# A twelve-stage decoder kernel: row-half scores in a cross attention, gain products on GpSimd in a feed-forward stage, and reordered work in six stages

**Profiler page.** The page is one execution under the profiler, slowest core; times in us unless marked ns, Lnnn a source line. Parts: engine busy times, 40 slices in busy tenths (PEclk is TensorE's granted clock), DMA queues, the critical chain, the costliest instruction groups (busy, mean ns, idle before and its releaser), DMA issues. The chain is left out here.

```text
span 3636.7 us, 54875 instructions
## 1 busy us (share of the span) xinstructions
PE 3035.0 (83%) x16888; PEld 2215.2 (61%) x16888; DVE 2529.9 (70%) x8002; ACT 1882.7 (52%) x5735; POOL 474.5 (13%) x589
## 2 busy tenths in 40 slices
PE   7986564979999999775599855699999999998566
PEld 5663332756777778552277632377777777776354
DVE  4657776248888887668855489667767776765664
ACT  4556775115655555456422234466666666664332
POOL 0003111001111110221111100111111111111000
PEclk9996555989999999885699876799999999997687
DMA  1004556000000000101100131000000000000011
GB/s 62 1 1 99 109 108 160 12 15 1 1 1 1 1 1 1 44 33 24 40 1 1 48 119 29 24 1 1 1 1 1 1 1 1 1 1 36 9 21 41
DMA packets 192416, 96.22 MB, mean 26 GB/s; under 512 B 186112, under 2 KB 190336, under 8 KB 190464
## 3 DMA queue, kind: packets, MB, share of 16 engines
q1 hardware_dynamic: 192128, 92.73, 10.3%
HBM read 44.47 MB, written 2.10 MB: 13 GB/s over the span
## 5 line engine op out<-in xcount | busy, mean ns | idle before, releaser
L336 PE MATMUL ps<-s_weights_b,s_XT 128*128 128x512 f32 (+1 forms) x640 | 301.7, 602 | 17.8 <-ACT s_XT L749 7.1
L2292 ACT ACTIVATE L3A_probs<-L3A_masked,L3A_negmax 128x128 f32<-128x128 f32 (+1 forms) x512 | 233.1, 467 | 89.9 <-DVE L3A_negmax L2343 89.8
L2262 PE MATMUL ps<-s_weights_b,L3A_OT 128*128 128x256 f32 x1024 | 263.1, 380 | 0.0
L2215 POOL TENSOR_TENSOR L3A_rstd<-L3A_ve,s_mhalf 128x4 f32<-128x4 f32 x144 | 145.2, 1009 | 822.0 <-DVE L3A_ve L2175 822.0
L2343 DVE CUSTOM_DVE_ANT_0 L3A_masked<-ps,L3A_hidden,L3A_negrstd 128x128 f32<-128x128 f32 (+1 forms) x512 | 192.5, 414 | 86.2 <-PE ps L2234 75.2
L336 PE MATMUL ps<-s_weights_b,s_Xc 128*128 128x512 f32 x512 | 240.9, 593 | 0.0
L869 ACT ACTIVATE L0X_pf<-ps,L0X_bias,L0X_qscale 128x512 int16<-128x512 f32 x256 | 196.6, 784 | 79.0 <-DVE L0X_bias L902 78.6
L2140 ACT ACTIVATE s_oT<-ps 128x128 bf16<-128x128 f32 x576 | 151.8, 278 | 141.4 <-PE ps L336 140.6
L2199 DVE TENSOR_TENSOR L3A_rot<-ps,L3A_G 128x512 f32<-128x512 f32 x144 | 99.6, 692 | 177.6 <-ACT s_oT L2140 131.9
L899 DVE TENSOR_REDUCE L0X_negmax<-ps 128x2 f32<-128x1024 f32 x128 | 156.1, 1219 | 62.5 <-PE ps L813 61.6
L336 PEld LDWEIGHTS ps<-s_weights_b,s_XT 128*128 128x128 f32 x640 | 123.3, 211 | 102.5 <-issue 71.4
(11 more groups left out here) (524 smaller groups left out, 8301.6 us busy)
## 6 DMA issues: line engine op xcount, KB each, us to landing
s_weights_b<-w_L3A SPq DMA_DIRECT2D x1, 9984.0 KB, 26.9
s_weights_b<-w_L1A SPq DMA_DIRECT2D x1, 7936.0 KB, 21.2
s_weights_a<-w_L2F SPq DMA_DIRECT2D x1, 4224.0 KB, 13.4
s_weights_b<-w_L1F SPq DMA_DIRECT2D x1, 3840.0 KB, 11.8
s_weights_b<-w_L3F SPq DMA_DIRECT2D x1, 3136.0 KB, 11.4
s_weights_a<-w_L2A SPq DMA_DIRECT2D x1, 2898.0 KB, 10.8
s_weights_a<-w_L0F SPq DMA_DIRECT2D x1, 2176.0 KB, 10.1
s_X<-x SPq DMA_DIRECT2D x1, 2048.0 KB, 8.4
```

The lines of the kernel that those rows point to most:

```text
L336: last = pe.matmul(out, lhs(k), rhs(k), start=(k == 0), stop=(k == n - 1))
L2215: p.tensor_tensor(rstd[:, j, 4 * slot(g):4 * slot(g) + 4], src[:, j, :], c.mhalf[:, 0:4], ALU.pow).then_inc(pow_ready, 1)
L2262: last = pe.matmul(c.bank(3)[:, j * DM:(j + 1) * DM], OT[:, u % 4, j * P:(j + 1) * P], w["wo"][:, h, :], start=(h == 0 and j == 0), stop=( ...
L2292: last = a.activation(pr[:, u % 4, cols], ms[:, u % 2, cols], ACT.Exp, bias=nmx[:, h, j:j + 1], scale=-1.0, accum_out=sm[:, h, j:j + 1])
```

**Old kernel.**

| what | us |
|---|---|
| device time, median of 2 runs | 3632.88 |
| the profiled execution | 3638.49 |
| span of its core | 3636.7 |

**Task.**

```python
# L0 attention: causal softmax attention, 16 heads of 16
# L0 and L1 cross attention, 16 heads of 16; _qdq rounds to 8-bit levels and back
q = _qdq(x) @ _qdq(wq).T + bq          # L1; L0 quantizes q, k and the probabilities
attn = softmax(einsum('bnhd,bmhd->bhnm', q, k) / sqrt(Dh))
out = _qdq(einsum('bhnm,bmhd->bnhd', attn, v)) @ _qdq(wp).T + bp
# L1 feed-forward: ternary weights, 8-bit activations, RMS norms with gains g1, g2, g3
h = silu(linear_bit(x, w1, g1)) * linear_bit(x, w2, g2)      # 1024 wide
out = linear_bit(h, w3, g3)
# L2 attention: chunked linear attention, then attn * rsqrt(mean(attn**2)) * rms_w @ Wo
# L3 feed-forward: as L1 without gains, with a Walsh-Hadamard transform before w_down
out = h_bitlinear(silu(bitlinear(x, w_gate)) * bitlinear(x, w_up), w_down)
```

**Change tried.** L1X: each score matmul is cut into two that use 64 rows and 256 columns each, for even and odd halves of the heads, in two PSUM banks; four of them are issued together, and the probabilities have four buffers for two. Its setup is reordered, and part of it moved from DVE to ACT and POOL.

```diff
-                def scores(u):
-
-                    b, j, ch = u // U, u // KC % TT, u % KC
-                    if b and u % U == 0:
+                def scores(p):
+
+                    b, j = p // TT, p % TT
+                    if b and j == 0:
                         pe.wait_ge(q_ready, KC * b)
                         pe.wait_ge(kd_ready, b)
-                    if u >= 2:
-                        pe.wait_ge(diff_ready, u - 1)
-                    pe.matmul(c.bank(4 + u % 2), qT[:, b % 2, ch, j * P:(j + 1) * P], kd[:, b % 2, ch].rearrange("p h m -> p (h m)"),
-                              start=True, stop=True).then_inc(scores_made, 1)
+                    if p:
+                        pe.wait_ge(diff_ready, KC * p)
+                    for ch in range(KC):
+                        for x in range(2):
+                            r = slice(x * HALF, (x + 1) * HALF)
+                            last = pe.matmul(c.bank(4 + x)[:, ch * WIDE:(ch + 1) * WIDE], qT[r, b % 2, ch, j * P:(j + 1) * P],
+                                             kd[r, b % 2, ch].rearrange("p h m -> p (h m)"), start=True, stop=True)
+                    last.then_inc(scores_made, KC)
 
                 def turn(u):
...
                 scores(0)
                 for u in range((NS + 2) * U):
                     b, r = u // U, u % U
-                    if u + 1 < NS * U:
-                        scores(u + 1)
+                    if u % 2 and u + 1 < NS * U:
+                        scores((u + 1) // KC)
...
                 def differences(u):
                     eng.wait_ge(scores_made, u + 1)
-                    s_ = c.bank(4 + u % 2).rearrange("p (h m) -> p h m", h=HC)
-                    v(eng.tensor_reduce(mx[:, u % U, :], s_, AX.X, ALU.max))
-                    if u >= 2:
-                        eng.wait_ge(turned, u - 1)
-                    v(eng.tensor_tensor(pr[:, u % 2, :].rearrange("p (h m) -> p h m", h=HC), s_, spread(mx[:, u % U, :], CTX),
-                                        ALU.subtract), diff_ready, free=True)
+                    s_ = c.ps[:, 4:6, u % 2 * WIDE:(u % 2 + 1) * WIDE].rearrange("p x (h m) -> p x h m", m=CTX)
+                    m_ = mx[:, u % U, :].rearrange("p (x h) -> p x h", x=2)
+                    v(eng.tensor_reduce(m_, s_, AX.X, ALU.max))
+                    if u >= 4:
+                        eng.wait_ge(turned, u - 3)
+                    v(eng.tensor_tensor(pr[:, u % 4, :].rearrange("p (x h m) -> p x h m", x=2, m=CTX), s_,
...
@@ -1757,28 +1786,28 @@
             def _(eng):
                 v = Counted(eng, S.vec_step)
                 eng.wait_ge(S.loaded, 16)
...
                     v(eng.tensor_scalar(Vall[:, 0:SEQS, :, 2 * DH + u], c.ones[:, 0:SEQS * PAIRS].rearrange("p (s g) -> p s g", s=SEQS),
-                                        w["um"][:, u:u + 1], None, ALU.mult), free=True)
-                eng.wait_ge(kv_made, 1)
-                for ch in range(KC):
-                    v(eng.tensor_scalar(kT[:, ch, 0:SEQS, :], c.bank(ch).rearrange("p (s m) -> p s m", s=SEQS),
-                                        w["bk"][:, ch:ch + 1], None, ALU.add))
-                for s_ in range(SEQS):
-                    eng.wait_ge(kv_made, 2 + s_ // 2)
-                    t_ = tmp[:, s_ % 2, :]
-                    v(eng.tensor_tensor(t_, c.bank(2 + s_ // 2)[:, (s_ % 2) * DM:(s_ % 2 + 1) * DM], w["bv"], ALU.add))
-                    for u in range(2):
-                        v(eng.tensor_scalar(Vall[:, s_, :, u * DH:(u + 1) * DH],
-                                            t_.rearrange("p (g u d) -> p g u d", u=2, d=DH)[:, :, u, :], w["um"][:, u:u + 1], None,
-                                            ALU.mult))
-                v(eng.memset(c.On[:], 0.0))
-                v(eng.tensor_scalar(bqs[:], w["bq"], DH ** -0.5, None, ALU.mult), bqs_ready, free=True)
-                row_scales(v, xs, c.X[:, TT:2 * TT, :], x_scaled)
+                                        w["um"][:, u:u + 1], None, ALU.mult), ones_ready, free=True)
+                eng.wait_ge(xq_ready, TT)
+                row_scales(v, xs, c.X[:, 2 * TT:3 * TT, :], x1_scaled)
+                for p in range(SEQS // 2):
+                    eng.wait_ge(kv_made, 2 + p)
+                    if p >= 2:
+                        eng.wait_ge(v_masked, 2 * (p - 1))
+                    v(eng.tensor_tensor(biased[p % 2][:], c.bank(2 + p).rearrange("p (s d) -> p s d", s=2), over(w["bv"], 2),
+                                        ALU.add), v_biased)
 
             @block.tensor
             def _(pe):
...
+                    context_values(p)
 
             @block.scalar
             def _(a):
...
-                act_xq(a, 0, 0)
                 S.act_xT(a)
+
+                def mask_values(p):
+                    a.wait_ge(v_biased, p + 1)
+                    for u in range(2):
+                        a.activation(Vall[:, 2 * p:2 * p + 2].rearrange("p s g c -> p (s g) c")[:, :, u * DH:(u + 1) * DH],
+                                     biased[p % 2][:].rearrange("p t (g u d) -> p (t g) u d", u=2, d=DH)[:, :, u, :], ACT.Copy,
+                                     scale=w["um"][:, u:u + 1]).then_inc(v_masked, 1)
+
+                mask_values(0)
                 a.wait_ge(bqs_ready, 1)
                 act_q(a, 0)
+                for p in range(1, SEQS // 2):
+                    mask_values(p)
 
...
```

```diff
                 def transform(t):
 
-                    pe.wait_ge(uT_ready, t + 1)
-                    for ch in range(FCH // 2):
-                        two = c.bank(5 + ch // 2)[:, (ch % 2) * 2 * P:(ch % 2 + 1) * 2 * P]
-                        pe.matmul(two, uT[:, ch, :], hx[:, 0:2 * P], start=True, stop=False)
-                        last = pe.matmul(two, uT[:, ch + FCH // 2, :], hx[:, P:3 * P], start=False, stop=True)
+                    for ch in range(FCH):
+                        if ch % 4 == 0:
+                            pe.wait_ge(uT_ready, 2 * t + ch // 4 + 1)
+                        last = pe.matmul(c.bank(5 + ch // 4)[:, (ch % 4) * P:(ch % 4 + 1) * P], uT[:, ch, :], w["h128"],
+                                         start=True, stop=True)
                     last.then_inc(had_made, 1)
 
                 def down(t):
+                    if hadamard and s < NT:
+                        turn_inputs(s)
                     if hadamard and 2 <= s < NT + 2:
                         transform(s - 2)
                     if s >= LAG:
                         down(s - LAG)
-                    if s < NT:
+                    if not hadamard and s < NT:
                         turn_inputs(s)
 
             @block.scalar
...
-                    last = XQ - 1
                     if norms:
-                        if t:
-                            eng.wait_ge(xround_ready, t)
-                        for q in range(XQ):
-                            v(eng.tensor_tensor(qx[:, q, :], row(t), w["g1" if q == 0 else "g2"], ALU.mult), free=q < last)
-                        v(eng.tensor_reduce(am[:, t, 0:XQ], qx[:], AX.X, ALU.max, apply_absolute_value=True))
...
                 def across_chunks(t):
 
-                    src, dst = h[:, t % HB, :], hb[:]
-                    for s in (1, 2):
+                    src, dst = h[:, t % HB, :], hb[:, t % 2, :]
+                    for s in (1, 2, 4):
                         a_, b_ = (y.rearrange("p (g two x) -> p g two x", two=2, x=s * P) for y in (src, dst))
                         v(eng.tensor_tensor(b_[:, :, 0, :], a_[:, :, 0, :], a_[:, :, 1, :], ALU.add), free=True)
                         v(eng.tensor_tensor(b_[:, :, 1, :], a_[:, :, 0, :], a_[:, :, 1, :], ALU.subtract),
-                          u_ready if s == 2 else None)
+                          u_ready if s == 4 else None)
                         src, dst = dst, src
 
                 def hidden_mean(t):
+                def gain_input(t):
+                    if t >= 2:
+                        g.wait_ge(xround_ready, t - 1)
+                    g.tensor_tensor(qx[:, t % 2, 0, :], row(t), w["g1"], ALU.mult)
+                    g.tensor_tensor(qx[:, t % 2, 1, :], row(t), w["g2"], ALU.mult).then_inc(qx_ready, 1)
+
...
                     if norms and s + 1 < NT:
                         power(s + 1, 0, xmean_ready, xrr_ready)
+                    if norms and s + 2 < NT:
+                        gain_input(s + 2)
```

```diff
-                for u in range(TT):
-                    last = project(pe, c.bank(6)[:, u:u + 1], lambda k: sq[:, k, u * P:(u + 1) * P],
-                                   lambda k: c.ones[:, 0:1], PCH)
-                last.then_inc(S.y_made, 1)
+            project(pe, c.bank(0)[:, j * DM:(j + 1) * DM], lambda k: OT[:, k, j * P:(j + 1) * P], lambda k: w["wo"][:, k, :], PCH)
+
+        def pe_squares(pe, t=0):
+
+            pe.wait_ge(sq_added, t + 1)
+            for u in range(TT):
```

(116 more changed lines are left out.)

92 lines of the change are left out of this document (56 added, 36 removed).

**Forecast.** Each stage was given its own limit (the cycle through PE, then DVE, in L3F; DVE in L1F; PE in L2A) and the savings summed by stage: 3633 - 89 = 3544 us, range 3505 to 3592 us.

**Outcome.** Faster: a run takes 2.9% less time than it did.

The kernel takes 3528.27 us (median of 2 runs, 3527.24 to 3529.31) against 3632.88 us before: ratio 0.9712, 95% interval 0.967 to 0.9754, so 2.9% faster. The span of the profiled execution fell from 3636.7 to 3527.5 us, by 109.2 us; the profiled execution of before ran 5.6 us above the median of its kernel and that of after 1.0 us, hence the larger difference of the spans. In what follows lengths of stages are taken between the times at which SP issues the loads of the weights, and they add up to the spans.

What follows compares the result with a forecast made beforehand.

Steps and rivals of the forecast that it cites:

- L3F, forecast -23: L3F: halved matmul columns in the cycle, 22 us more DVE work; of 46 us left, half expected as PE's clock may fall.
- L0X, forecast -10: L0X: a better order of work saves 10 us, an estimate, since no row prices a better order.
- L1X, forecast -19: L1X: row halves side by side save 8 us in the loop; in the setup, earlier scaling of first rows saves 11 us.
- its worst case: POOL slows DVE, lower clock doubles PE's part of L3F's cycle, L1X's shared score banks add waits: together about 3650 us.
- L1F, forecast -11: L1F, bound by DVE: the products with the gains, 12.1 us, go to POOL, saving 11 us.
- L2A, forecast -12: L2A, bound by PE: a quarter of 144 one-column matmul records stay; 12 us saved, a little given back to POOL's additions.
- L0A, forecast -6: L0A: a better order of work saves 6 us, an estimate, since no row prices it.
- Start and stores, forecast -8: Kernel's start and end: the early start and the stores within L3F save 8 us of the serial load and store.

**Why the prediction was right in its total and wrong in its largest terms.**

The kernel was forecast at 3544 us, range 3505 to 3592 us, faster by over 2%; it took 3528.27 us, 2.9% faster. The main cause is the shorter transform in L3F: L3X and L3F, without the end of the kernel, gave 54.3 us. With the transform of before put back alone (two butterfly levels, 256 columns, one copy) L3X and L3F together took 307.5 us in place of 256.4, and DVE waited 75.5 us for PE again, where it had waited 4.3 us. Second is L0X with 31.5 us: with ACT's side steps put back to their old slots alone, it took 343.2 us in place of 312.2. Against them L1X lost 24.4 us.

- **L3F, forecast -23, measured -54.3 us.** The mechanism was right: fewer columns in the cycle of turning, copying, transform, maximum and rounding, after which DVE is the limit. The forecast took DVE's wait of 67.9 us before the maximum less 22 us of new work, 46 us, and kept "only half, since PE's clock may fall with less work". That halving is the step that failed most in size. The low clock was already in that cycle before: in most tiles the transform ran in part at the 1.2 GHz level, and a step from tile to tile then took 13.0 to 14.6 us, with 11.6 us at the full clock. Once DVE was the limit, the low clock (0.54 while the transform runs) cost nothing that shows, as the steps were even at 10.2 us in the middle of the stage. And the 46 us themselves were too few, since DVE waited less before the gating as well: the wait before the maximum fell by 63.6 us and that before the gating from 15.0 to 4.0 us, while DVE's busy time rose by 19.4 us, 55.2 us in all. A part that the forecast left out, the copy of the turned rows in two halves, was worth 13.9 us when it was undone alone; the place of the inputs' transpose was worth 4.2 us.
- **L0X, forecast -10, measured -31.5 us.** The forecast put down an estimate, since "no row prices a better order". The trace of before had such a row: PE's score matmuls waited 35.5 us for ACT's copy of the turned q, a copy that stood in ACT's list behind exponentials which it did not need. With ACT's side steps back in their old slots the wait came back, 35.1 us, and the gain was gone. With DVE's side step made whole again alone, L0X took only 3.4 us more, about the 3.3 us by which the same code varied; the lead on ACT is the cause.
- **L1X, forecast -19, measured +24.4 us.** The setup did what was said, 10.9 us for 11. The step that failed is "row halves that run side by side should halve the scores, but DVE and ACT soon limit, so -8 us in the loop". They do run side by side: the scores of two units, eight records of 256 columns over 64 rows, took 1.13 us at the full clock, where those of one unit before, two records of 512 columns over 128 rows, took 1.02 to 1.13 us. The Trainium skill, TensorE: Matmul & The Clock Gate, Part 3 (Packing small matmuls — row/col tiling), says that matmuls in different row groups run concurrently; that agrees with these rows. But scores of a pair need both banks free, so PE, in its fixed order, waited for DVE's second difference before work that was ready. The loop took 171.3 us in place of 136.0, at a granted clock of 0.74 in place of 0.90. With full rows in alternating banks it took 135.9 us, and with the halves kept and only moved behind the turn and the values, L1X as a whole took 161.4 us in place of 191.4. The forecast had named this as part of its worst case, and gave it no place in the sum.
- **L1F, forecast -11, measured -6.6 us.** The products left DVE (12.1 us), but POOL's work beside it made two small scalings on DVE longer, by 4.9 us by the rows. The scalings that met no product of POOL kept their 0.23 us in the same trace; no run tests it.
- **L2A, forecast -12, measured -13.5 us.** The term held: 108 records less, and POOL's additions cost PE nothing that shows. No run undid it.
- **L0A, forecast -6, measured -12.2 us.** ACT's wait for the maxima fell from 90.3 to 4.0 us; PE was busy for 230.0 of the 264.6 us before, which bounds what that could bring. No run undid it either, and the same code varied from 250.8 to 254.7 us.
- **Start and stores, forecast -8, measured 3.2 + 6.5 = 9.7 us.** The last store moves 256 KB and not 2048 KB.
- The untouched stages gave 5.9 us, 3.2 of them in L3A and 3.0 in L2X. The change did not cause the 3.2 us: in five of the seven other runs with the changed kernel L3A took 1012.2 to 1012.5 us, as before. L2X took 96.3 to 97.7 us in all of them, 99.8 us before, and the cause stays open.

The errors of L1X (+43 us), L3F (-31) and L0X (-21) nearly cancel, and that is luck. The range held the time, but the terms would not have told which part of the change to take back: with L1X's loop as it was, the kernel takes 3498.17 us.

**What to carry to other kernels.**

An engine that runs a fixed list pays for a wait with all that stands behind it. Ask of each wait whether the work behind it is ready: moving the paired scores behind ready work gave 30 us, and moving ACT's copies ahead of work that didn't need them gave 31 us, with not one instruction less.

When a matmul lies in a cycle whose tiles vary in length (11.6 and 13 to 14.6 us here), price it at the low clock; if another engine can be made the limit, as DVE here with 22 us more of work, the clock's changes drop out. Faster instructions bought with fewer free buffers should be priced as a wait, not as busy time.

**What the runs showed of the hardware that was not expected.**

- In the steady loop of L3F PE's granted clock fell and rose within one tile: 1.00 for the transposes, 0.54 for the transform, and 1.00 for the down projection and the gates, all within 7.5 us. Before the transposes PE had stood 2.5 us, and between them and the transform 0.45 us. The next tile's transform ran at 0.54 as well. With the copy in one piece the steps from rounding to rounding varied from 8.8 to 12.1 us, and with it in halves they were even at 10.2 us in the middle of the stage.
- Scalings of 128x2 elements on DVE took 418 ns in the mean in place of 228 while POOL multiplied 128x256 tiles from SBUF; one that met a product ended when the product did. The reduction over 128x512 beside them took 679 ns, 686 before.
